# A selective scan: conv and gates in two visits to Silu's table, and four preparation steps at later states

## What was changed

Four steps move to later states: the projection from 3 to 5, the output sum from 5 to 6, the row products from 4 to 5 and the copies of the rows from 5 to 6. ScalarE returns to exp's table after the two conv activations, makes the factors of state n + 2 as in every other state, and goes back to Silu's table for the two gates. TensorE's gate matmuls stand at state 3, behind the sum there, and no longer at state 2.

```diff
         SUM_LAG = 4
-        GATE_AT, PROJECT_AT, FINISH_AT = 1, 3, 5
-        SILU_AT, SILU_GATE_AT, BC_AT, HIGH_AT = 2, 3, 4, 5
+        GATE_AT, PROJECT_AT, FINISH_AT = 1, 5, 6
+        SILU_AT, SILU_GATE_AT, BC_AT, HIGH_AT = 2, 3, 5, 6
...
                 if n == SILU_AT:
+                    act.preload_act_table_set("silu_and_others")
                     for dt in range(DT):
                         take_conv(k, par, dt, early)
+                    act.preload_act_table_set("natural_log_exp_and_others")
                 if n == SILU_GATE_AT:
+                    act.preload_act_table_set("silu_and_others")
                     for dt in range(DT):
                         take_gate(k, par, dt, early)
                     act.preload_act_table_set("natural_log_exp_and_others")
...
                         s = k * STATES + n
-                        ahead = n == SILU_GATE_AT and not final
-                        if not ahead and s + 2 < CHUNKS * STATES:
+                        if s + 2 < CHUNKS * STATES:
                             decays(s + 2)
                         if not final:
                             front_step(k + 1, 1 - par, n, first and par == 0)
-                        if ahead:
-                            decays(s + 2)
...
-                        if n == SILU_AT and not final:
+                        if n == SILU_GATE_AT and not final:
                             gates(b1, c1, k + 1)
```

## What the kernel has to compute

```python
xt = conv1d_causal(xs, conv_w)                      # 4 taps, per channel
xc = silu(xt + conv_b)
x_dbl = xc @ x_proj_w.T                             # dt_r (8), Bm (16), Cm (16)
delta = softplus(dt_r @ dt_proj_w.T + dt_proj_b)
def step(hprev, inp):                               # over the tokens
    dA = exp(dt_t[:, :, None] * A)
    hn = dA * hprev + (dt_t * x_t)[:, :, None] * B_t[:, None, :]
    y = einsum('bdn,bn->bd', hn, C_t)
y = (ys + xc * D) * silu(zg)
out = y @ out_proj_w.T + x
```

## Baseline

| | |
|---|---|
| time, median of 3 runs | 1153.93 us (1145.31 to 1165.26) |
| the profiled execution's own time | 1155.6 us |
| its span, slowest core | 1153.8 us (cores 1145.8 to 1153.8) |
| PE busy | 1012.5 us (88%) |
| DVE busy | 924.2 us (80%) |
| ACT busy | 750.4 us (65%) |
| POOL busy | 528.8 us (46%) |
| granted TensorE clock, by core | 0.920 to 0.930 |

### Profiler output for the unedited kernel

The page is one execution under the profiler, slowest core; times in us unless marked ns, Lnnn a source line. Parts: engine busy times, 40 slices in busy tenths (PEclk is TensorE's granted clock), DMA queues, the critical chain, the costliest instruction groups (busy, mean ns, idle before and its releaser), DMA issues. The chain is left out here.

```text
span 1153.8 us, 16502 instructions; the slowest of 8 cores (1145.8 to 1153.8 us)
## 1 busy us (share of the span) xinstructions
PE 1012.5 (88%) x5878; PEld 503.1 (44%) x5878; DVE 924.2 (80%) x906; ACT 750.4 (65%) x1257; POOL 528.8 (46%) x291
## 2 busy tenths in 40 slices
PE   7796979897969696679997978989799999999997
PEld 2242434332424232237775433434455555555553
DVE  0799888889898989945564999357899999999990
ACT  4663747475757574425664575426389999999896
POOL 0697797989898989940000584006400000000000
PEclk8786787999898998999998999998899999999998
DMA  5654453555454655512334600001500000000000
GB/s 127 173 151 123 129 158 124 163 144 163 143 160 142 168 148 158 156 45 34 45 42 45 239 0 1 1 0 38 128 1 2 1 11 2 11 1 2 10 1 10
DMA packets 74859, 92.31 MB, mean 80 GB/s; under 512 B 36044, under 2 KB 38809, under 8 KB 74137
## 3 DMA queue, kind: packets, MB, share of 16 engines
q1 hardware_dynamic: 73994, 90.61, 29.4%
q10 hardware_dynamic: 784, 0.66, 0.3%
HBM read 80.74 MB, written 3.67 MB: 73 GB/s over the span
## 5 line engine op out<-in xcount | busy, mean ns | idle before, releaser
L266 POOL TENSOR_TENSOR mb_weighted<-mb_states,mb_c_row 128x1024 f32<-128x1024 f32 x127 | 297.4, 2353 | 43.7 <-PE mb_y L480 26.7
L480 PE MATMUL mb_y<-mb_weighted,mb_ident 128*128 128x512 f32 x512 | 267.0, 656 | 57.4 <-POOL mb_weighted L266 49.4
L1939 DVE TENSOR_REDUCE at_unit_max<-at_shared 128x1 f32<-128x1024 f32 x256 | 294.9, 1215 | 14.6 <-PE at_shared L1807 14.6
L1722 ACT ACTIVATE at_probs<-at_scores 128x512 f16<-128x512 f32 x512 | 274.8, 606 | 17.4 <-PE at_scores L1835 10.4
L480 PEld LDWEIGHTS mb_y<-mb_weighted,mb_ident 128*128 128x128 f32 x512 | 103.6, 209 | 212.7 <-issue 136.1
L1835 PE MATMUL at_scores<-at_q_stack,at_k_stack 97*128 97x512 f16 x512 | 184.0, 382 | 0.1
L607 DVE TENSOR_TENSOR_SCAN mb_states<-mb_decay,mb_states,mb_slots 128x512 f32<-128x512 f32 x140 | 172.3, 1268 | 6.4
L1846 PEld LDWEIGHTS at_out<-at_v_stack,at_probs 128*128 128x128 f16 x2048 | 115.6, 97 | 100.9 <-ACT at_probs L1722 30.3
L1807 PE MATMUL at_shared<-at_k_stack,at_q_stack 96*128 96x512 f16 x512 | 155.7, 386 | 4.0 <-DVE at_unit_max L1939 3.9
L1846 PE MATMUL at_out<-at_v_stack,at_probs 128*128 128x65 f16 x2048 | 143.4, 193 | 5.0 <-ACT at_summed L1729 4.3
L244 POOL TENSOR_TENSOR mb_pool_drive<-mb_du,mb_b_row 128x1024 f32<-128x1024 f32 x48 | 112.9, 2353 | 32.3 <-DMA mb_b_row<-bc_rows 32.3
(11 more groups left out here) (245 smaller groups left out, 1280.5 us busy)
## 6 DMA issues: line engine op xcount, KB each, us to landing
mb_c_row<-bc_rows SPq DMA_DIRECT2D x128, 256.0 KB, 3.7
mb_scan_rows<-bc_rows SPq DMA_DIRECT2D x80, 256.0 KB, 3.8
mb_b_row<-bc_rows SPq DMA_DIRECT2D x48, 256.0 KB, 3.9
at_k_stack<-at_k_parts SPq DMA_DIRECT2D x24, 128.0 KB, 2.4
x<-selected SPq DMA_DIRECT2D x16, 128.0 KB, 2.7
dk_xpad<-x SPq DMA_DIRECT2D x16, 128.0 KB
ak_sin<-in_sin_table SPq DMA_DIRECT2D x1, 2048.0 KB, 12.3
ak_cos<-in_cos_table SPq DMA_DIRECT2D x1, 2048.0 KB, 17.2
```

Source lines behind the costliest of these rows:

```text
L266: pool.tensor_tensor(weighted[:, s % SUMMANDS, :, :], states[:, :, n, :], c_sb[:, s % C_ROWS:s % C_ROWS + 1, :].broadcast_to([128, DT, T]) ...
L480: pe.matmul(y_ps[:, dt, :], ident_sb[:, :], weighted[:, s % SUMMANDS, dt, :], start=n == 0, stop=n == STATES - 1).then_inc(summed, 1)
L1722: last = act.activation(probs[:, g % PROBS, j * T:(j + 1) * T], bank, ACT.Exp)
L1939: dve.tensor_reduce(unit_max[:, blk % 2, q_tile, span:span + 1], shared[:, bank, :], AX.X, ALU.max).then_inc(freed[bank], 1)
```

## Timing with the edit

Faster: a run takes 0.55% less time than it did.

| | before | after |
|---|---|---|
| time, median of 20 runs | 1154.23 us | 1145.11 us |
| profiled execution: own time, span | 1155.6, 1153.8 us | 1145.7, 1143.9 us |
| ratio, 95% interval | | 0.9945 [0.9928, 0.9962] |
| ACT busy (slowest core) | 750.4 us | 766.6 us |

The change makes the kernel faster by 0.55%, 6.3 us of 1154. The ratio leaves out executions in which one die's cores were slowed; the medians do not.

A forecast was written before the change was run, and what follows sets the result against it. It took GpSimd as nearly full, about 54 us of a chunk, and VectorE about as much, tied together. Net gain 2.8 - 1.9 = 0.9 us, times seven, about 6 us: 1148 us, range 1138 to 1159 us.

The forecast's parts named there:

- Where the time is lost (GpSimd and VectorE around states 4 and 5): First-stage scan chunk: GpSimd idles 2.40 and 0.48 us for late sums, VectorE 2.81 us for late factors of state 5.
- VectorE's 3.12 us at state 15 as a tie between the two engines: At state 15 of the chunk shown, VectorE idles 3.12 us waiting for GpSimd's drive, which ties the two together.
- A gap of about 1.9 us at state 6: ScalarE needs 4.4 us before state 6's row copy; VectorE covers 2.46 us, so about 1.9 us opens and passes to GpSimd.
- 2.8 - 1.9 = 0.9 us per chunk, times seven: First-stage scan: VectorE's gap at state 5 goes, a smaller one opens at state 6; about 6 us net, giving 1148 us.
- The later places of projection, rows and output sum should cost nothing: In the scan's chunks, projection, row products and rows move later but still lie ahead of the softplus, at no cost.
- Seven equal chunks: The change acts in seven of the first stage's eight chunks; the forecast multiplied one net gain of 0.9 us by seven.
- The slow rival: Rows copied behind state 8's decays hold TensorE at the delta matmuls; both loads show, 18 us, 1172 us; slower 0.03.

## Afterwards

### Why the prediction was right in its number and wrong in its reason

The forecast was 1148 us, 6 us faster, within 2%. Measured: 1145.1 us, ratio 0.9945 [0.9928, 0.9962], 6.3 us faster. **The main cause is TensorE's clock behind a wait.** In the kernel before, TensorE idles 2.64 us for the conv in the chunk read; its clock is then granted at 0.50, so the gate matmuls take 3.48 us, the sum behind them comes late, GpSimd waits 2.40 us for it and VectorE 2.81 us for factors that ScalarE makes after the gates. The change puts a sum ahead of the gates, the idle wait is 0.97 us, the clock stays at 1.00 and the gates take 1.99 us. Filling the wait in the kernel before with zero matmuls, and nothing else, took the median chunk from 57.00 to 55.34 us; the change takes it to 56.12. In the filled kernel, chunks where the clock fell behind a wait of 2.42 us took 56.80 to 56.97 us, and chunks where it did not fall 55.3 us.

- **Where the time is lost (GpSimd and VectorE around states 4 and 5): right.** GpSimd's wait went from 2.40 to 0.34 us, and VectorE's of 2.81 us is gone.
- **VectorE's 3.12 us at state 15 as a tie between the two engines: not so in a chunk at full clock.** This wait is that long only in the first two chunks, where the clock of the kernel before is lowered; on core 2 after the change, at a lowered clock too, it is 0.81 and 0.82 us there. In the later chunks it is 0.79 to 1.30 us before and 0.78 to 0.83 us after.
- **A gap of about 1.9 us at state 6, paid by the loop: right.** It measured 1.80 us, and two further table loads made it 4.39 us and the chunk 2.66 us longer.
- **2.8 - 1.9 = 0.9 us per chunk, times seven: right in size for a chunk at full clock (0.88 us in the median), wrong as an account.** This is the step that failed: the 2.81 us was credited to the exponentials of state 5 going ahead of the gates. With TensorE's order and the later places of the change, but a single visit to the table, that gap fell to 1.32 us and the chunk took 55.34 us, less than with the split. So the split costs 0.78 us per chunk. TensorE's order with the later places is worth 57.00 - 55.34 = 1.66 us, and 1.66 - 0.78 is the 0.88 us seen. The row of 3.48 us for the gates stood in the rows; I read it as waiting for the conv and did not hold it against the 1.88 us that the same number of matmuls of this shape takes elsewhere. That the two amounts nearly cancel to the forecast's 0.9 us is luck.
- **The later places of projection, rows and output sum should cost nothing: wrong in both directions.** Alone they made the median chunk 57.83 us, 0.8 longer, and the output sum then waits for the projection (0.94 us in the chunk read). With the split and the gates' new place, but the four steps at their old places, it was 58.47 us, as TensorE stood 3.70 us at the projection. With the later places and the split, but the gates back at state 2, the kernel was 0.66% slower than before.
- **Seven equal chunks: wrong.** On the slowest profiled cores 3.3 us came ahead of the first gate product, the two chunks up to 224 us gave 5.7 us (121.7 to 116.0), and the five distances behind them 0.7 us together. The profiled pair differs by 9.9 us of span, more than the ratio's 6.3 us.
- **The slow rival (rows holding TensorE at the delta matmuls, 1172 us) did not come.** TensorE waits 0.35 us there after the change.

The level of the slowest pair of cores is a part of the metric. Grouping the executions behind the ratios by their lowest mean clock, those of before with all cores at 0.94 or more take 1145.6 us (mean of 6), those with a pair at 0.92 to 0.93 take 1153.6 us (21; one at 0.906 is left out). After the change the groups are 1142.4 us (2, at 0.95 or more) and 1144.6 us (15, at 0.93 to 0.94). This grouping is mine and joins several sessions. It suggests a gain of 3.2 us where no pair is lowered, about half of seven times 0.88 us, and of 9.0 us where one is. So the measured 6.3 us is a mixture of the two, and its nearness to the forecast is luck in this respect too. Why such pairs arise in one execution and not in another stays open: no run here controls it.

### What to carry to other kernels

When an in-order engine waits, price what stands behind the wait at the clock it will have then: compare each matmul group's duration with the same shape elsewhere before you put a gap down to the order. Here useless work of 1.88 us in such a wait gained as much per chunk (1.66 us) as the reordering did without its split, though it did not keep the clock up in every chunk. Pieces of a schedule change do not add up: here the split with the old places, the later places alone, and the whole without the gates' new place were each slower than before, so test the whole with one piece taken out as well as one piece alone.

### What the runs showed of the hardware

- Behind waits of 2.64 and 2.77 us the gates ran at a granted clock of 0.50 to 0.58 in whole or in part (3.48 and 2.65 us for the gates); behind waits of 0.83, 0.97 and 1.79 us it was 1.00 (1.99 us each time). Behind waits of 2.42 us in the filled kernel it was either (1.99 us in some chunks, 3.46 to 3.63 us in others), so the length of the one wait does not decide alone. I had not expected waits this short to cost the clock.
- A table load is 1.28 us, and in the kernel after the change the gate behind one starts 0.02 us later (227.28 + 1.28 against 228.58 us). The Trainium skill ("ScalarE: Activation LUTs", What ACT_TABLE_LOAD costs) has about 1283 ns for the load, which agrees, and about 1380 ns of drain with it, of which these rows show none on the engine's line.
- The clock was held at 0.81 for pairs of neighbouring cores. After the change, 128 to 142 us, core 0 and then core 2 of the same die (the granted clock is the third number from the end):

```profile
128.00:142.00 14.00, 12.46 (x29) 5.25 (x29) 13.08 (x11) 7.88 (x14) 14.00 (x7) 1.00 0.65 161
```

```profile
128.00:142.00 14.00, 14.00 (x28) 6.01 (x27) 13.73 (x12) 10.67 (x16) 13.65 (x7) 0.81 0.56 148
```

In the profiled execution of the kernel before all four pairs were at 0.81 in this stretch, after the change one. The Trainium skill ("TensorE: Matmul & The Clock Gate", Part 1) tells of a limiter at 13/16 that takes the whole die once three of its cores run dense matmuls; the level agrees, the reach does not: cores 0 and 1 stood at 1.00 beside 2 and 3 at 0.81.
